# Attention and gated FFN on eight cores: five of seven key tiles of each step moved by DMA, their low parts on GpSimd, three of four heads normalised on ScalarE, and a PSUM bank of their own for the rope projections

### What does this kernel compute?

```python
# x (2, 1024, 512); Wq, Wo 32 heads of 128; Wk, Wv 8 heads of 128
q, k, v = x @ Wq.T, x @ Wk.T, x @ Wv.T            # split into heads
q, k = rope(q), rope(k)                           # q*cos + rotate_half(q)*sin
scores = q @ k.T / sqrt(128)                      # each k, v head serves 4 q heads
scores = where(abs(i - j) < 128, -inf, scores)    # the near band is masked OUT
out = softmax(scores) @ v
x = layernorm(x + out @ Wo.T)
base = x @ W_base.T + b_base
w = sparsemax(x @ W_router.T + b_router)          # 8 experts
h = einsum('bsd,edr->bser', x, lora_A)            # rank 16
x = layernorm(x + base + einsum('bser,bse,ero->bso', h, w, lora_B))
```

### What does the change do?

The number of moved tiles rises from 3 to 5 (tiles 2 to 6), and step 12 is moved too. The 32 by 32 blocks are transposed in place in `p`, which is laid out tile by tile (`[P, 2, TV, H, P]`), and `p_blocks` is dropped; a DMA then reads 20 runs of 32 floats on each of 32 partitions, where it read 3 of 128 floats, and writes 20 times 32 floats side by side. One weight load is issued between the two halves of the 16 DMAs. The low parts of all moved tiles are made on GpSimd (`VECTOR_LOWS` is empty). GpSimd normalises head 0 only, and ScalarE heads 1 to 3, in all steps but those that follow a light one. `ps_t` goes from two banks to one, and the bank that comes free, `ps_r`, takes the rope projections. ScalarE makes the high parts of the first weights, 22 matmuls warm TensorE up where 9 did, and the orders of all engines are rewritten for first, middle and light steps.

```diff
-WARM_UP = 9
+WARM_UP = 22
-    MOVED_STEPS = range(1, STEPS - 4)
+    MOVED_STEPS = range(1, STEPS - 3)
-    MOVED = 3
+    MOVED = 5
     FROM_MOVED = TV - MOVED
-    high_on_act = [w for w in sum(step_splits, []) if w[:2] != ("wq", G)]
+    high_on_act = [w for w in split_on_pool if w[:2] != ("wq", G)]
-        p = sb("p", [P, 2, H, KEYS])
+        p = sb("p", [P, 2, TV, H, P])
-        ps_t = ctx.enter_context(nc.psum_tensor("ps_t", [P, 2, BANK], F32))
+        ps_t = ctx.enter_context(nc.psum_tensor("ps_t", [P, BANK], F32))
-        ps_m = ctx.enter_context(nc.psum_tensor("ps_m", [P, BANK], F32))
+        ps_m, ps_r = (ctx.enter_context(nc.psum_tensor(name, [P, BANK], F32)) for name in ("ps_m", "ps_r"))
-        p_blocks = sb("p_blocks", [P, MOVED, BLOCKS, H, BLOCK])
-        pM_hi, pM_lo = sb("pM_hi", [P, MOVED, HP], F32R), sb("pM_lo", [P, MOVED, HP], F32R)
+        pM_hi, pM_lo = (sb(name, [P, BLOCKS, MOVED, H * BLOCK], F32R) for name in ("pM_hi", "pM_lo"))
         def rope_bank(r):
-            return startup_bank(r) if r < 6 else ps_m[:]
+            return startup_bank(r) if r < 6 else ps_r[:]
+        def pool_heads(s):
+            return range(H) if s and is_light(s - 1) else range(1)
+        def act_heads(s):
+            return range(len(pool_heads(s)), H)
+        POOL_LOWS = range(FROM_MOVED, TV)
+        VECTOR_LOWS = range(POOL_LOWS.stop, TV)
+        def turn_bank(s, t):
+            return ps_r[:] if is_light(s) and t % 2 else ps_t[:]
...
# SyncE
-            def move(s):
+            def move(s, pairs):
                 sp.wait_ge(blocks_turned, H * (moved_until(s) + 1))
...
-                for a in range(BLOCKS):
-                    for b in range(BLOCKS):
-                        rows, to = slice(a * BLOCK, (a + 1) * BLOCK), slice(b * BLOCK, (b + 1) * BLOCK)
-                        sp.dma_start(pM_raw[to, :, a * H * BLOCK:(a + 1) * H * BLOCK],
-                                     p_blocks[rows, :, b].rearrange("p t h r -> p t (h r)")).then_inc(moved, 16)
+                of_b = p[:, s % 2, FROM_MOVED:].rearrange("p t h (b r) -> p (t h) b r", b=BLOCKS)
+                for a, b in pairs:
+                    rows, to = slice(a * BLOCK, (a + 1) * BLOCK), slice(b * BLOCK, (b + 1) * BLOCK)
+                    sp.dma_start(pM_raw[to, a].rearrange("p t (h r) -> p (t h) r", r=BLOCK),
+                                 of_b[rows, :, b]).then_inc(moved, 16)
...
                 if has_moved(s):
-                    move(s)
+                    move(s, PAIRS_OF_BLOCKS[:HALF_WAY])
+                    load(i)
+                    i += 1
+                    loads -= 1
+                    move(s, PAIRS_OF_BLOCKS[HALF_WAY:])
...
# TensorE, a middle step
+            def step(s):
+                first, value, second = step_rope(s, 0), step_value(s), step_rope(s, 1)
+                turn_p(s, 0)
+                scores(s + 1, 0)
+                scores(s + 1, 1)
+                turn_p(s, 1)
+                times_wo(s - 1)
+                scores(s + 1, 2)
+                times_v(s, 0)
+                project(first)
+                scores(s + 1, 3)
+                times_v(s, 1)
+                if value is not None:
+                    project_v(value)
+                else:
+                    project(second)
+                for t in range(FROM_MOVED, TV):
+                    times_v(s, t)
+                if value is not None:
+                    project(second)
...
# ScalarE
+            def norm(s, h):
+                act.wait_ge(inverted, s * H + h + 1)
+                nc.scalar.activation(row(s, h), row(s, h), ACT.Copy,
+                                     scale=row_inv[:, s % 2, h:h + 1]).then_inc(normed_last, 1)
...
# ScalarE, a middle step
+                for t in range(FROM_MOVED, TV):
+                    moved_high(s, t)
+                exp(s + 1, 3)
+                if value is not None:
+                    v_high(value)
+                if 3 in act_heads(s + 1):
+                    norm(s + 1, 3)
+                qk_high(first)
...
+                o_high(s)
+                for w in todo:
+                    split_high(*w)
...
# VectorE
             def mask_max(s, h):
+                if h == 0 and s >= 2 and has_moved(s - 2):
+                    dve.wait_ge(moved, 16 * BLOCKS * BLOCKS * (moved_until(s - 2) + 1))
...
             def turn_blocks(s, h):
-                nc.vector.transpose(p_blocks[:, :, :, h, :].rearrange("p t b r -> p (t b) r"),
-                                    p[:, s % 2, h, FROM_MOVED * P:].rearrange("p (n r) -> p n r", r=BLOCK))\
-                    .then_inc(blocks_turned, 1)
+                blocks = row(s, h)[:, FROM_MOVED:]
+                dve.wait_ge(*normed_by(s, h))
+                nc.vector.transpose(blocks, blocks).then_inc(blocks_turned, 1)
...
# GpSimd, a middle step
+                split(*todo.pop(0))
+                norm(s + 1, 0)
+                split(*todo.pop(0))
                 if has_moved(s):
-                    for t in range(FROM_MOVED + 1, TV):
+                    for t in POOL_LOWS:
                         moved_low(s, t)
+                rotated(first)
+                qk_low(first)
```

More of the change, by code:

```diff
@@ L109, in is_light, with late_rope, left_rope @@
         return step_rope(s, 0) is None
+    def late_rope(s):
+        return step_rope(s, 1) if step_value(s) is None else None
+    def left_rope(s):
+        return step_rope(s, 1) if s >= 0 and step_value(s) is not None else None
     def step_value(s):
@@ L503, in _ @@
             split(*split_order[6])
[L504 to L511, removed]
+            def step(s):
+                before, first = left_rope(s - 1), step_rope(s, 0)
+                todo = (split_order[7:8] if s == 0 else []) + step_splits[s]
+                if before is not None:
@@ L536, in _, with light_step @@
+                for h in pool_heads(s + 1)[1:]:
+                    norm(s + 1, h)
+                for w in todo:
+                    split(*w)
+            def light_step(s):
+                if s + 1 < STEPS:
+                    for h in range(H):
+                        norm(s + 1, h)
                 if s == STEPS - 2:
@@ L539, in _ @@
                     add_ident(0)
-                    split(*todo.pop(0))
+                    split("wq", G, 0)
                     split_end(2)
                     add_ident(1)
-                for w in todo:
-                    split(*w)
+                    split("wq", G, 1)
+                else:
+                    for w in step_splits[s]:
+                        split(*w)
+            for s in range(STEPS):
+                if is_light(s):
+                    light_step(s)
+                else:
+                    step(s)
         @block.tensor
@@ L659, in times_wo @@
             def times_wo(s):
[L661 to L663 removed]
+                if step_value(s) is not None:
+                    pe.wait_ge(v_split, step_value(s) + 1)
+                if s:
                     pe.wait_ge(y_added, s)
@@ L785, in _ @@
                 turn_p(s, 0)
-                turn_p(s, 1)
-                if more:
+                if has_moved(s - 1):
                     scores(s + 1, 0)
                     scores(s + 1, 1)
-                if more and s and not is_light(s):
+                turn_p(s, 1)
+                if has_moved(s - 1):
                     times_wo(s - 1)
-                if s == 0:
-                    pe.wait_ge(v_split, 3)
-                    project(first)
+                elif more:
+                    scores(s + 1, 0)
+                    scores(s + 1, 1)
@@ L796, in _ @@
                 times_v(s, 0)
                 turn_p(s, 2)
-                if not more:
-                    times_wo(s - 1)
                 if more:
                     scores(s + 1, 2)
-                if first is not None and s:
-                    pe.wait_ge(y_added, s)
-                    project(first)
+                else:
+                    times_wo(s - 1)
                 times_v(s, 1)
                 turn_p(s, 3)
-                if more and is_light(s):
+                if more:
@@ L808, in _ @@
                     scores(s + 1, 3)
                 times_v(s, 2)
[L810 to L819, removed]
+                turn_p(s, 4)
@@ L820, in _ @@
                 times_v(s, 3)
-                if more and is_light(s):
+                if more and not has_moved(s - 1):
                     times_wo(s - 1)
-                if 5 < turned_in(s):
-                    turn_p(s, 5)
-                if s == STEPS - 1:
+                turn_p(s, 5)
+                if not more:
                     turn_y(0, 0)
                 times_v(s, 4)
-                if 6 < turned_in(s):
-                    turn_p(s, 6)
-                if value is not None:
-                    pe.wait_ge(v_split, value + 1)
-                    project(second)
+                turn_p(s, 6)
@@ L833, in _ @@
+            for s in range(STEPS):
+                if is_light(s):
```

(244 more changed lines are left out.)

221 lines of the change are left out of this document (117 added, 104 removed).

### What does the profiler show before the change?

One profiled execution on the slowest core, in us unless ns is written; L12 is line 12 of the kernel. 1 busy time (PEld: TensorE's weight loads), 2 busy tenths in 40 slices (PEclk: granted clock), 3 DMA queues, 4 the chain that ended last, 5 costly groups with the idle time before them and its releaser, 6 DMA issues.

```text
span 425.3 us, 6450 instructions; the slowest of 8 cores (421.8 to 425.3 us)
## 1 busy us (share of the span) xinstructions
PE 402.2 (95%) x2302; PEld 343.8 (81%) x2302; DVE 281.4 (66%) x582; ACT 213.4 (50%) x366; POOL 301.5 (71%) x274
## 2 busy tenths in 40 slices
PE   5986999999999999999999999999999997999995
PEld 2875999888888789888888888778888895787785
DVE  3599987857484775758485857747584655765654
ACT  4313466636363655646464546536564644556421
POOL 1492888877696979877797969778697964557800
PEclk8998999999999999999999999999999999899999
DMA  8952031442522244442425243432524120211001
GB/s 195 313 155 56 2 124 52 105 94 46 129 73 53 80 117 100 103 98 43 131 74 124 62 85 91 101 87 43 131 74 125 51 99 2 74 59 42 0 2 49
DMA packets 29663, 36.60 MB, mean 86 GB/s; under 512 B 4160, under 2 KB 21568, under 8 KB 29632
## 3 DMA queue, kind: packets, MB, share of 16 engines
q1 hardware_dynamic: 29632, 36.20, 32.1%
HBM read 27.01 MB, written 0.52 MB: 65 GB/s over the span
## 4 chain that ended last, share of the span: by engine, by line
PE 70%; DVE 9%; SPq 7%; DMA 6%; ACT 3%; issue 3%; POOL 1%; DVEq 0%; ACTq 0%
PE ps_m L550 8%; PE ps_m L552 7%; PE ps_m L551 7%; SPq L354 7%; PE ps_t L624 6%; PE ps_s L550 6%; PE ps_s L552 6%; PE ps_s L551 5%; PE ps_o L653 5%; PE ps_o L650 4%; PE ps_o L651 4%; DMA p<-in_xT 3%; PE ps_m L670 3%; PE ps_m L671 3%; PE ps_m L675 3%
## 5 line engine op out<-in xcount | busy, mean ns | idle before, releaser
L453 POOL TENSOR_SCALAR p<-p,row_inv 128x896 f32<-128x896 f32 x64 | 65.4, 1027 | 56.1 <-DVE row_inv L1134 56.1
L884 ACT ACTIVATE p<-p,neg_max 128x896 f32<-128x896 f32 x64 | 67.0, 1047 | 48.5 <-DVE neg_max L1129 48.4
L890 ACT CAST pT_hi<-ps_t 128x512 fp32r<-128x512 f32 x79 | 44.3, 584 | 61.8 <-PE ps_t L624 61.8
L1126 DVE CUSTOM_DVE_ANT_0 p<-ps_s,mask 128x896 f32<-128x896 f32 x64 | 68.9, 1076 | 3.4 <-PE ps_s L552 3.4
L1139 DVE TENSOR_TENSOR pT_lo<-ps_t,pT_hi 128x512 fp32r<-128x512 f32 x79 | 54.3, 688 | 19.3 <-ACT pT_hi L890 18.3
L550 PE MATMUL ps_s<-k_hi,q_hi 128*128 128x512 f32 (+1 forms) x128 | 50.6, 395 | 3.3 <-DVE q_lo L1112 3.3
L552 PE MATMUL ps_s<-k_hi,q_lo 128*128 128x512 f32 (+1 forms) x128 | 48.1, 376 | 0.0
L551 PE MATMUL ps_s<-k_lo,q_hi 128*128 128x512 f32 (+1 forms) x128 | 47.9, 374 | 0.0
L459 POOL TENSOR_TENSOR pM_lo<-pM_lo,pM_hi 128x512 fp32r<-128x512 f32 x33 | 42.3, 1298 | 5.7 <-ACT pM_hi L898 5.7
L624 PEld LDWEIGHTS ps_t<-ident,p 128*128 128x128 f32 x316 | 38.1, 140 | 9.0 <-POOL p L453 1.6
L624 PE MATMUL ps_t<-ident,p 128*128 128x128 f32 x316 | 45.0, 273 | 0.0
(11 more groups left out here) (266 smaller groups left out, 1119.8 us busy)
## 6 DMA issues: line engine op xcount, KB each, us to landing
stage<-in_wq SPq DMA_DIRECT2D x18, 512.0 KB, 4.5
pM_lo<-p_blocks SPq DMA_DIRECT2D x176, 48.0 KB, 2.0
stage<-in_wo SPq DMA_DIRECT2D x16, 512.0 KB, 4.4
stage<-in_wk SPq DMA_DIRECT2D x8, 256.0 KB, 4.3
stage<-in_wv SPq DMA_DIRECT2D x4, 512.0 KB, 4.4
p<-in_xT SPq DMA_DIRECT2D x4, 256.0 KB, 6.0
p<-in_xT SPq DMA_DIRECT2D x2, 512.0 KB, 9.1
stage<-in_wv SPq DMA_DIRECT2D x2, 256.0 KB, 6.7
```

Of the source, the lines that this page charges most:

```text
L453: nc.gpsimd.tensor_scalar(p[:, s % 2, h, :], p[:, s % 2, h, :], row_inv[:, s % 2, h:h + 1], 1.0, ALU.mult, ALU.mult).then_inc(normed, 1)
L884: nc.scalar.activation(p[:, s % 2, h, :], p[:, s % 2, h, :], ACT.Exp, bias=neg_max[:, s % 2, h:h + 1], scale=SCALE, accum_out=row_sum[:, s ...
L890: nc.scalar.copy(pT_hi[:, k % 2, :], ps_t[:, k % 2, :]).then_inc(pT_hi_done, 1)
L1126: nc.vector.tensor_tensor_reduce(p[:, j, h, :], ps_s[:, h % 2, 0:KEYS], mask[:, s % I, :], 1.0, MASKED, ALU.add, ALU.max, row_max[:, j, h: ...
```

### What were the times without the change?

| | before |
|---|---|
| time, median of 3 runs | 426.99 us (426.51 to 427.5) |
| profiled execution's own time | 427.28 us |
| span of its slowest core | 425.3 us |
| PE busy | 402.2 us, 95% |
| PE weight load | 343.8 us, 81% |
| GpSimd (POOL) busy | 301.5 us, 71% |
| VectorE (DVE) busy | 281.4 us, 66% |
| ScalarE (ACT) busy | 213.4 us, 50% |
| DMA queue of SyncE | 29632 packets, 36.20 MB, 32.1% of 16 engines |

### What happened to the run time?

Run time went down by 0.96%.

The changed kernel takes 422.15 us (median of 20 runs) against 426.44 us for the kernel before in the same runs: a ratio of 0.9904, 95% interval 0.9879 to 0.9928. It is faster by 1%, about a quarter of the 16 us that were forecast, and it spreads more: 19 of its 20 runs lie at 419 to 426 us, and one at 450.5, where the kernel before keeps to 425 to 427.5.

What follows compares the result with a forecast made beforehand. The tensor engine was taken to bound the middle; 15.4 us of transposes, most of 4.1 us of rope waits and 1 to 3 us at the start gave about 405 us, and 4 to 6 us of new waits led to 411 us, 401 to 440.

Steps and rivals of the forecast that it cites:

- the 16 us that were forecast: Whole kernel: predicted to take 411 us, 401 to 440, with a chance of 0.62 of being faster.
- 405 us with nothing new waiting: Whole kernel: the time after all gains on the path that sets the end; a step would take about 22.1 us.
- 4 to 6 us of new waits: Moves by DMA: waits expected over the kernel from runs shrinking from 512 to 128 bytes.
- TensorE bounds the middle, and other engines have room: Middle steps, 23.57 us each: tensor engine busy nearly always; GpSimd, ScalarE and VectorE don't become the bound by their sums.
- the 44 us that were forecast: ScalarE: normalisations taken over from GpSimd add about 44 us on top of 213, still with room.
- 27 tiles fewer to transpose, at 0.57 us each, give 15.4 us: TensorE: 60 tiles moved by DMA against 33; a tile priced at 45.0 / 79 = 0.57 us.
- The rope projections' own bank takes 4.1 us of waits away: TensorE: rope projections in their own bank remove most of the 4.1 us of waits on rope_s.
- The ring is about 20 us, under TensorE's 22.1: Moved tiles' buffers: five low parts 6.5 us, fourth head normalised and transposed, 16 DMAs 10.39 us, landing about 2 us.
- The other side, that a run costs 20 to 25 ns whatever its size and the kernel takes 445 us: Moves: each takes 14 to 17 us, ring 25 to 26 us, 12 steps each 2 us longer; slower given 0.35.
- nearer to bytes (a share of 0.62) than to runs (2.5): Moves' DMA share: 0.62 if bytes alone set it, 2.5 if runs alone; expected nearer to bytes.
- A start 1 to 3 us better: Start of the kernel: the reordered start may give 1 to 3 us.

### Why the forecast had the right sign and four times the size

The main cause of what was measured: the change makes each middle step about 1 us shorter, but it moves the tiles in runs of 128 bytes through a ring of buffers (released by TensorE, 16 DMAs out, the last lands, high and low parts made, multiplied, released) that is then as long as TensorE's cycle, and late steps, the first moved one above all (29.2 us against 23.4), take much of the gain back. With the same bytes in runs of 512 bytes the kernel took 415.07 us instead of 422.15, and with half of the moves left out 411.55 us.

Two steps of the forecast failed, and about equally: what a transposed tile costs TensorE, with the waits counted as gone, and how long the ring is. It had 405 us with nothing new waiting: the nearest run, with half of the moves left out, took 411.55, so the gain was sized some 6 us too large (step 1 still lost 1.6 us in that run). And it had 4 to 6 us of new waits: from 411.55 to 422.15 there are 10.6.

Point by point:

- **TensorE bounds the middle, and other engines have room.** Right for the steps that are not late: 22.35 or 22.53 us with 128-byte runs, with 512-byte runs and with half of the moves, against 23.37 or 23.56 before. ScalarE's busy time rose from 213.4 to 257.3 us, the 44 us that were forecast; no run changed that alone.
- **27 tiles fewer to transpose, at 0.57 us each, give 15.4 us.** Mis-sized. The 0.57 us were busy time divided by tiles, and the busy times of matmuls overlap: each of those below starts before the one ahead of it has ended. In the timeline of the kernel before, TensorE, start and duration:

```profile
203.28 0.39 PE L653 MATMUL ps_o<-pT_lo,v_hi 128*128 128x512 f32 x1
203.51 0.60 PE L624 MATMUL ps_t<-ident,p 128*128 128x128 f32 x4
203.86 0.48 PE L650 MATMUL ps_o<-pT_hi,v_hi 128*128 128x512 f32 x1
204.18 0.40 PE L651 MATMUL ps_o<-pT_hi,v_lo 128*128 128x512 f32 x1
204.41 0.40 PE L653 MATMUL ps_o<-pT_lo,v_hi 128*128 128x512 f32 x1
```

The four transposes hold the engine for 0.35 us from start to next start, and put 0.09 us more than the usual 0.23 between the two matmuls after them: 0.44 us a tile, 11.9 us for 27.

- **The rope projections' own bank takes 4.1 us of waits away.** The waits went, and others came. Waits of TensorE, core 0, of the kernel before, of the changed one, and of the one with 512-byte runs (us in total, times, longest):

```profile
PE ps_m L550 <- DVE rope_s L1089: 4.2, 11, 0.4
```

```profile
PE ps_o L708 <- POOL pM_lo L500: 4.8, 17, 0.6
```

```profile
PE ps_o L706 <- POOL pM_lo L498: 1.7, 5, 0.6
```

TensorE uses up a tile in three matmuls, 0.7 us, and GpSimd makes a low part in 1.29 us. In a late step TensorE therefore waits before each of the last tiles, 0.3 us at a time, and that is the ring again: with the last low part made on VectorE the kernel took 419.94 us, and with 512-byte runs no such wait is left in steps 2 to 11 of core 0 but a delay of about 0.35 us (from start to start) at the last tile of every other step. With both together a middle step became 1.0 us shorter, not the 1.5 us of the sum; two transposed tiles fewer and the wait for the rope give 1.3, and most of the rest was not traced.

- **The ring is about 20 us, under TensorE's 22.1.** The right mechanism, sized too short; this is the second of the two steps that failed. From the first issue to the last it is 11.7 us with the load in between (12.3 with the last issue, not 10.39); the last DMA lands 3.1 us after its issue in the median and up to 5.4, not 2; and the ring holds the first high part, 0.6 us, besides the five low parts. It does not hold the fourth head's normalisation and transpose, which were counted in it: SyncE waited for them once, 3.9 us, in the first moved step. The whole is 22.1 us in the median and up to 24.8, against TensorE's 22.35 to 22.53. With 512-byte runs the same parts give an estimate of 19.9 us, so the forecast's 20 us is the ring of runs four times as long. SyncE waited for the release of the buffers in 11 of 11 steps after the first, so that each delay is handed on; waits of SyncE in the changed kernel, slowest core:

```profile
SPq L389 <- PE ps_o L708: 88.1, 11, 9.6
```

Of the 80 middle steps in the trace 24 are over 22.9 us, which took 3.8 us back (228.2 against 224.4, medians of the cores). 15 of them are steps 9 and 11, on seven and eight cores, where the last DMA lands 3.4 to 5.2 us after its issue on every core; why there, no run shows. The other nine are scattered, and the kernel's time is that of the slowest core: it lay 2.0 us above the median core in the profile before and 3.8 us in the one after. With 512-byte runs no step was long.

- **The other side, that a run costs 20 to 25 ns whatever its size and the kernel takes 445 us.** Not borne out, and its own figures don't meet: 640 runs of 20 to 25 ns in each of 16 DMAs, on 16 engines, are 12.8 to 16 us, not 14 to 17. In the stretch in which a move has the queue to itself, core 0, of the changed kernel and then of the one with 512-byte runs (the last two figures are the DMA share and GB/s):

```profile
186.00:188.00 2.00, 2.00 (x13) 1.73 (x12) 1.74 (x3) 0.59 (x1) 0.54 (x1) 1.00 0.70 119
```

```profile
186.00:188.00 2.00, 2.00 (x13) 1.78 (x12) 1.93 (x3) 0.59 (x1) 0.00 (x0) 1.00 0.56 130
```

Over steps 2 to 11 of all cores the medians of such stretches are a share of 0.70 at 118 GB/s and of 0.53 at 123 GB/s. That is an estimate of 12 ns for a run of 128 bytes (0.70 of 16 engines, over 118000 / 128 runs in a us) and 35 ns for one of 512: the forecast that the cost would lie nearer to bytes (a share of 0.62) than to runs (2.5) held. So the queue keeps up with the moves alone. It does so no longer beside a weight load: 7 to 12 us after the first issue the share is 1.03 in the median, with 0.84 for 512-byte runs, and there, in the changed kernel, the fourth issue behind the load takes 1.37 us in the median (2.0 at most) instead of 0.63, and the first landing behind it 4.6 us instead of 2.4; with 512-byte runs that issue stays at 0.60 and that landing is 3.9. The load between the two halves of a move is part of the change, so it is these two together, short runs and the load beside them, that lengthen the ring; no run moved the load alone. The Trainium skill ("DMA: Bandwidth & Descriptors", "Why small descriptors are slow (HBM only)") says that moves within SBUF don't suffer from small descriptors, and that a 1 MB remote DMA in 128-byte packets still reaches 78% of the link. By the estimate above 128-byte runs go at 35 / (4 x 12) = 73% of the rate of 512-byte ones, not far from that figure; but that they don't suffer is not so here, where the shorter runs cost 7.1 us.
- **A start 1 to 3 us better.** Step 0 starts 3.7 us earlier, but lasts 1.7 us longer, in every variant alike. The longer warm-up shows no part in it: with 9 matmuls instead of 22 step 0 starts at 46.9 us instead of 46.6, and the kernel took 418.06 us. Which part of the rewritten start gives the 3.7 us was not tested.
- **Not foreseen: step 1.** The first moved step takes 29.2 us against 23.4. The blocks are transposed at the end of step 0 and its moves start some 3 us into step 1, where in the steady state they start before the step does, and weight loads stand in the same queue. The kernel before also started its first moves late, 4 us into the step, but they were out in 10.19 us and its step 1 took no longer than the others. SyncE's timeline, core 3, and the stretches around it (us, busy of PE, PEld, DVE, ACT, POOL, granted clock, DMA share, GB/s):

```profile
73.19 5.40 SPq L394 DMA_DIRECT2D pM_lo<-p  x8
78.63 0.68 SPq L373 DMA_DIRECT2D stage<-in_wq  x1
79.35 7.60 SPq L394 DMA_DIRECT2D pM_lo<-p  x8
```

```profile
82.00:85.00 3.00, 3.00 (x18) 2.65 (x17) 0.75 (x2) 0.81 (x1) 0.00 (x0) 1.00 1.41 192
...
88.00:91.00 3.00, 0.74 (x2) 0.30 (x2) 2.53 (x5) 1.93 (x4) 1.23 (x1) 1.00 0.47 91
91.00:94.00 3.00, 2.63 (x7) 1.58 (x8) 0.85 (x2) 3.00 (x6) 3.00 (x4) 0.76 0.00 0
94.00:97.00 3.00, 3.00 (x10) 2.08 (x10) 0.85 (x2) 0.22 (x1) 3.00 (x3) 0.67 0.00 0
```

The DMA share is 1.41 at 82 to 85 us and the second half of the issues takes 7.60 us; TensorE is idle from 87.4 to 89.7 us for want of the tiles, and then it runs with a granted clock of 0.76 and 0.67, that is, partly at 1.2 GHz instead of 2.4, which costs it again. With half of the moves left out the step took 25.0 us, with 512-byte runs 27.2. The last 1.6 us of the loss stay with half of the moves too and were not traced further.

Sum of the medians: -3.7 (start) +1.7 (step 0) +5.8 (step 1) -7.7 (steps 2 to 11) -3.3 (steps 12 and 13) -0.7 (end) = -7.9 us. Medians need not add up: the median core's span fell by 7.1 us (423.3 to 416.2). The slowest core of the profiled executions shows 425.3 - 420.0 = 5.3 us, and the timed runs 4.3 us.

### What carries over to other kernels?

Price what is taken off a pipelined engine by the distance from its start to the next instruction's start in the timeline, not by busy time over count. When a buffer goes round (filled by DMAs, worked on by one engine, read by another), add up the whole ring with the longest landing, not the median, and compare it with the cycle of the bounding engine: at equal length a late landing is paid in full (a ring of 22.1 us beside a cycle of 22.4 had 24 late steps of 80, one of 19.9 us none). Before cutting a DMA into shorter runs to save a buffer, look at the queue's share where other loads run beside it, not where the moves are alone: here 1.03 against 0.70.

### What did the runs show that was not expected?

Thirteen warm-up matmuls fewer made the kernel 4.1 us faster (418.06 us against 422.15; ratios 0.9789 and 0.9904, whose intervals don't meet, the first from three runs), although step 0 starts at the same time and nothing was changed after it. With 512-byte runs the same edit was worth much less (415.00 against 415.07, or 1.7 us by the ratios). It may be that a kernel in which two cycles are of equal length turns on such small shifts; that is a guess, and the way from the warm-up to the late steps is open. And over 10 to 15 us the granted clock was 0.50 to 1.00 over the eight cores with nine warm-up matmuls (0.78 in the median) and 0.59 to 1.00 with 22 (1.00 in the median), while step 0 started within 0.3 us of the same time.
